# Row maxima of two heads at once in the first attention, and expert inputs copied two tiles ahead in the mixture

## The diff under test

**Attention.** The maxima are computed from three of the six products, 48 rows in place of 96. A second copy of the odd heads' 48 rows is loaded at partitions 64 to 111 (`qo`, `ko`, two buffers, six more transfers of 64 KB a unit). `pe_bm` issues two matmuls, an even head on partitions 0 to 47 and an odd head on 64 to 111, into the two banks of one `bm` buffer, and DVE reduces both with one instruction of 2 x 512 columns. For the banks that this takes, `sc` is cut from two buffers of two banks to two of one bank: scores and exponentials go in pieces of 512 columns. PE's order for each head becomes: two score pieces, one pair of maxima, behind the second head the event, behind heads 0 and 2 the values.

**Experts.** The turn and the copy of the input run two tiles ahead (`xT` in three buffers), the copy-out moves from DVE to ACT, DVE's order becomes copy of n+2, gated n, address n. PE loads one expert number for each tile, between gate-and-up and the next turn; SP loads four row numbers at a time. `xg` has eight buffers.

```diff
--- before.py
+++ after.py
-    BM = 8
+    BM = 4
-    SETS = HG * NT * 2
+    PAIRS = HG // 2 * NT * 2
+    SC = 2 * HG
+    MAX_ROWS = 3 * HD
+    ODD = P // 2
+    STACK = 18
...
+        qo = [sb(f"qo{i}", [ODD + MAX_ROWS, HG // 2, T], BF16) for i in range(2)]
+        ko = [sb(f"ko{i}", [ODD + MAX_ROWS, HG // 2, T], BF16) for i in range(2)]
-        half_max = [sb(f"half_max{i}", [P, HG * NT, 2]) for i in range(2)]
+        half_max = [sb(f"half_max{i}", [P, HG, NT, 2]) for i in range(2)]
...
-        sc = [psum(f"sc{i}", 2 * HALF) for i in range(2)]
+        sc = [psum(f"sc{i}", HALF) for i in range(2)]
-        bm = [psum(f"bm{i}", HALF) for i in range(2)]
+        bm = [ctx.enter_context(nc.psum_tensor(f"bm{i}", [P, 2, HALF], F32)) for i in range(2)]
...
             def pe_bm(pe, n):
-                u, idx = n // SETS, n % SETS
-                h, tile, k = idx // (2 * NT), idx // 2 % NT, idx % 2
+                u, idx = n // PAIRS, n % PAIRS
+                hp, tile, k = idx // (2 * NT), idx // 2 % NT, idx % 2
...
-                    pe.wait_ge(stacked[u % 2], 16 * 12 * (u // 2 + 1))
+                    pe.wait_ge(stacked[u % 2], 16 * STACK * (u // 2 + 1))
                 if n >= 2:
                     pe.wait_ge(max_done, n - 1)
-                pe.matmul(bm[n % 2][:, :], qs[u % RING][0:KROWS, h, tile * P:(tile + 1) * P],
-                          ks[u % RING][0:KROWS, h, k * HALF:(k + 1) * HALF], start=True, stop=True).then_inc(mm_b, 1)
+                pe.matmul(bm[n % 2][:, 0, :], qs[u % RING][0:MAX_ROWS, 2 * hp, tile * P:(tile + 1) * P],
+                          ks[u % RING][0:MAX_ROWS, 2 * hp, k * HALF:(k + 1) * HALF], start=True, stop=True)
+                pe.matmul(bm[n % 2][:, 1, :], qo[u % 2][ODD:ODD + MAX_ROWS, hp, tile * P:(tile + 1) * P],
+                          ko[u % 2][ODD:ODD + MAX_ROWS, hp, k * HALF:(k + 1) * HALF], start=True, stop=True
+                          ).then_inc(mm_b, 1)
 
-            def pe_scores(pe, G, h):
+            def pe_scores(pe, G, h, j):
...
-                n = HG * G + h
+                n = SC * G + 2 * h + j
                 if n >= 2:
                     pe.wait_ge(exp_done, n - 1)
...
-                for j in range(2):
-                    s0 = (2 * sp + j) * P
-                    mm = pe.matmul(sc[n % 2][:, j * HALF:(j + 1) * HALF], ks[u % RING][:, h, s0:s0 + P],
-                                   qs[u % RING][:, h, th * HALF:(th + 1) * HALF], start=True, stop=True)
-                mm.then_inc(mm_c, 1)
+                s0 = (2 * sp + j) * P
+                pe.matmul(sc[n % 2][:, :], ks[u % RING][:, h, s0:s0 + P],
+                          qs[u % RING][:, h, th * HALF:(th + 1) * HALF], start=True, stop=True).then_inc(mm_c, 1)
...
                 for G in range(GROUPS + 6):
...
-                    for half in range(2):
-                        if G < GROUPS:
-                            pe_scores(pe, G, 2 * half)
-                        maxima(2)
-                        if G < GROUPS:
-                            pe_scores(pe, G, 2 * half + 1)
-                        maxima(1)
-                        if half == 0 and G in event:
-                            pe_misc(pe, event[G])
-                        if 0 < G <= GROUPS:
-                            pe_av(pe, G - 1, half)
-                        maxima(1)
+                    for h in range(HG):
+                        if G < GROUPS:
+                            pe_scores(pe, G, h, 0)
+                            pe_scores(pe, G, h, 1)
+                        if pairs:
+                            pe_bm(pe, pairs.pop(0))
+                        if h == 1 and G in event:
+                            pe_misc(pe, event[G])
+                        if h % 2 == 0 and 0 < G <= GROUPS:
+                            pe_av(pe, G - 1, h // 2)
...
-                dve.tensor_reduce(half_max[n // SETS % 2][:, idx // 2, idx % 2:idx % 2 + 1], bm[n % 2][:, :], AX_X, ALU.max
+                dve.tensor_reduce(half_max[u % 2][:, 2 * hp:2 * hp + 2, tile, k], bm[n % 2][:, :, :], AX_X, ALU.max
...
-                act.activation(E[:, G % 2, h, :], sc[n % 2][:, :], ACT.Exp, scale=0.25).then_inc(exp_done, 1)
+                act.activation(E[:, G % 2, h, j * HALF:(j + 1) * HALF], sc[n % 2][:, :], ACT.Exp, scale=0.25
+                               ).then_inc(exp_done, 1)
...
+            def sp_odd(sp, u):
+                hg = u % 2
+                sp.wait_ge(parts_out, 16 * (u // 2 + 1))
+                if u >= 2:
+                    sp.wait_ge(max_done, PAIRS * (u - 1))
+                for dst, w, which in ((qo[u % 2], 0, Q_PARTS), (ko[u % 2], 1, K_PARTS)):
+                    for i, s in enumerate(which[0:MAX_ROWS // HD]):
+                        sp.dma_start(dst[ODD + i * HD:ODD + (i + 1) * HD, :, :],
+                                     d_parts[w, s, hg * 64:(hg + 1) * 64].rearrange("(h o d) t -> o d h t", o=2, d=HD)[1]
                                      ).then_inc(stacked[hg], 16)
...
                 sp_stack(sp, 0)
+                sp_odd(sp, 0)
                 sp_stack(sp, 1)
+                sp_odd(sp, 1)
                 sp_parts(sp, 1)
                 sp_stack(sp, 2)
                 sp_stack(sp, 3)
                 sp_neg(sp, 0)
+                sp_odd(sp, 2)
                 for b in range(B):
                     sp_neg(sp, 2 * b + 1)
+                    if b + 1 < B:
+                        sp_odd(sp, 2 * b + 3)
...
                         sp_stack(sp, 2 * b + 4)
                         sp_stack(sp, 2 * b + 5)
+                        sp_odd(sp, 2 * b + 4)
...
-        XR, YR, GROUP = 6, 6, 16
+    XR, YR, GROUP = 8, 6, 4
-        xT = [sb(f"xT{i}", [P, P]) for i in range(2)]
+        xT = [sb(f"xT{i}", [P, P]) for i in range(3)]
...
+                def expert_of(n):
+                    return nc.values_load_multi_w_load_instructions(
+                        m.expert[0:1, n:n + 1], engines=(mybir.EngineType.PE,), min_val=0, max_val=NE - 1)[1][0]
...
+                experts = {0: expert_of(0)}
                 turn(0)
+                turn(1)
                 for n in range(TILES + 2):
-                    if n % GROUP == 0 and n < TILES:
-                        experts = experts[-2:] + list(nc.values_load_multi_w_load_instructions(
-                            m.expert[0:1, n:n + GROUP], engines=(mybir.EngineType.PE,), min_val=0, max_val=NE - 1)[1])
-                        head = n - len(experts) + GROUP
                     if n < TILES:
-                        gate_up_mm(n, experts[n - head])
+                        gate_up_mm(n, experts[n])
                     if n + 1 < TILES:
-                        turn(n + 1)
+                        experts[n + 1] = expert_of(n + 1)
+                    if n + 2 < TILES:
+                        turn(n + 2)
...
                 copy_in(0)
-                for n in range(TILES + 2):
-                    if n < TILES:
-                        gated(n)
-                    if n + 1 < TILES:
-                        copy_in(n + 1)
-                    if n >= 2:
-                        address(n - 2)
-                        copy_out(n - 2)
+                copy_in(1)
+                for n in range(TILES):
+                    if n + 2 < TILES:
+                        copy_in(n + 2)
+                    gated(n)
+                    address(n)
...
+                def copy_out(n):
...
+                    act.activation(y[n % YR][:, :], y_ps[n % 2][:, 0:P], ACT.Copy).then_inc(y_out, 1)
```

More of the change, by code:

```diff
@@ L301, in _ @@
                 for i in range(4):
-                    pe.matmul(sc[i // 2][:, i % 2 * HALF:(i % 2 + 1) * HALF], QW[i // 2],
-                              xnb[:, i % 2 * HALF:(i % 2 + 1) * HALF], start=True, stop=True).then_inc(mm_a, 1)
+                    pe.matmul(first_qk[i], QW[i // 2], xnb[:, i % 2 * HALF:(i % 2 + 1) * HALF],
+                              start=True, stop=True).then_inc(mm_a, 1)
                 for k in range(len(first_events) - 1):
                     pe_misc(pe, k)
-                for n in range(SETS):
+                for n in range(PAIRS):
                     pe_bm(pe, n)
                 pe_misc(pe, len(first_events) - 1)
-                for n in range(SETS, BM * LEAD):
+                for n in range(PAIRS, BM * LEAD):
                     pe_bm(pe, n)
                 for G in range(GROUPS + 6):
[L312 to L317, removed]
-                    for half in range(2):
-                        if G < GROUPS:
-                            pe_scores(pe, G, 2 * half)
-                        maxima(2)
-                        if G < GROUPS:
-                            pe_scores(pe, G, 2 * half + 1)
-                        maxima(1)
-                        if half == 0 and G in event:
+                    pairs = list(bm_units(G))
+                    for h in range(HG):
+                        if G < GROUPS:
+                            pe_scores(pe, G, h, 0)
```

(40 more changed lines are left out.)

33 lines of the change are left out of this document (16 added, 17 removed).

## The computation

```python
# layer 0: attention over the 1024 positions of each image, 8 heads of 16 channels
w = jnp.einsum('bct,bcs->bts', q * scale, k * scale)       # scale = 16 ** -0.25
w = jax.nn.softmax(w.astype(jnp.float32), axis=-1)
a = jnp.einsum('bts,bcs->bct', w, v)
# layer 2, second part: mixture of 16 experts, the 2 best for each of the 8192 tokens
hid = _silu(x @ wg) * (x @ wu)
acc = acc + ce[:, None] * (hid @ wd)
```

## Baseline

| | |
|---|---|
| runs | 4293.04, 4312.42, 4312.71 us |
| profiled execution, span from first to last instruction | 4303.2 us |
| mean granted clock of TensorE | 0.879 of full speed |
| PE matmul / PE weight load busy | 3438.5 us (80%) / 2128.0 us (49%) |
| DVE / ACT / POOL busy | 3076.0 us (71%) / 1871.6 us (43%) / 1093.0 us (25%) |
| first attention | from about 22 us to 1050 us of the span |
| experts of the mixture | from about 1671 us to 2081 us |

### Its profile

The page is one execution under the profiler, slowest core; times in us unless marked ns, Lnnn a source line. Parts: engine busy times, 40 slices in busy tenths (PEclk is TensorE's granted clock), DMA queues, the critical chain, the costliest instruction groups (busy, mean ns, idle before and its releaser), DMA issues. The chain is left out here.

```text
span 4303.2 us, 131223 instructions
## 1 busy us (share of the span) xinstructions
PE 3438.5 (80%) x54119; PEld 2128.0 (49%) x54119; DVE 3076.0 (71%) x7658; ACT 1871.6 (43%) x4392; POOL 1093.0 (25%) x1947
## 2 busy tenths in 40 slices
PE   5999999997779622777557999999868999999519
PEld 1222222221357511444425778887547788877404
DVE  7777777773856641333567899999778999998377
ACT  1556555565244201222435665555346665554200
POOL 1000111100000274333104554332226543332000
PEclk6999999998889756999757999999859999999559
DMA  6022222200000111111210000000000000000118
GB/s 136 13 39 51 51 51 51 51 5 9 0 1 1 74 51 41 46 50 47 91 53 8 14 9 9 9 9 6 5 7 10 9 14 9 4 9 6 47 50 304
DMA packets 98607, 155.93 MB, mean 36 GB/s; under 512 B 17060, under 2 KB 60969, under 8 KB 97728
## 3 DMA queue, kind: packets, MB, share of 16 engines
q1 hardware_dynamic: 83776, 120.28, 10.8%
q0 software_dynamic: 13088, 23.06, 1.8%
q10 hardware_dynamic: 1152, 4.19, 0.2%
HBM read 103.21 MB, written 45.30 MB: 35 GB/s over the span
## 5 line engine op out<-in xcount | busy, mean ns | idle before, releaser
L2055 ACT ACTIVATE s_E<-s_Y,s_M 128x9 f32<-128x9 f32 (+38 forms) x2048 | 656.5, 392 | 626.4 <-DVE s_M L1968 624.2
L343 DVE TENSOR_REDUCE half_max<-bm 128x1 f32<-128x512 f32 x1024 | 653.2, 684 | 228.8 <-PE bm L264 224.2
L1869 PE MATMUL g_x<-s_ik,s_iqm 128*32 128x1 f32 (+63 forms) x16384 | 673.7, 280 | 25.3 <-DVE g_o L1951 11.6
L455 ACT ACTIVATE E<-sc 128x1024 f32<-128x1024 f32 x512 | 521.0, 1024 | 358.9 <-PE sc L278 348.1
L1963 DVE SCALAR_TENSOR_TENSOR s_Y<-s_Y,g_x 128x9 f32<-128x9 f32 (+38 forms) x2048 | 576.4, 281 | 47.3 <-PE g_x L1869 1.2
L1881 PE MATMUL g_p<-mats,s_E 128*128 128x128 f32 x3072 | 450.0, 284 | 43.2 <-ACT s_E L2055 39.5
L264 PE MATMUL bm<-ks,qs 96*128 96x512 bf16 x1024 | 416.3, 409 | 74.7 <-DVE half_max L343 43.8
L1869 PEld LDWEIGHTS g_x<-s_ik,s_iqm 128*32 128x32 f32 x16384 | 392.3, 116 | 151.1 <-issue 74.8
L1881 PEld LDWEIGHTS g_p<-mats,s_E 128*128 128x128 f32 x3072 | 340.2, 144 | 110.7 <-ACT s_E L2055 65.7
L264 PEld LDWEIGHTS bm<-ks,qs 96*128 96x128 bf16 x1024 | 99.2, 97 | 551.1 <-DVE half_max L343 455.5
L1968 DVE TENSOR_REDUCE s_M<-s_Y 128x4 f32<-128x8 f32 (+56 forms) x512 | 350.8, 685 | 0.2
(11 more groups left out here) (353 smaller groups left out, 5155.2 us busy)
## 6 DMA issues: line engine op xcount, KB each, us to landing
e_spread<-d_gate SPq DMA_DIRECT2D x64, 512.0 KB, 6.1
d_parts<-parts SPq DMA_DIRECT2D x8, 1536.0 KB, 5.9
qs<-d_parts SPq DMA_DIRECT2D x96, 128.0 KB, 8.4
ks<-d_parts SPq DMA_DIRECT2D x96, 128.0 KB, 12.2
me_xg<-d_xs SPq DMA_DIRECT2D x144, 65.0 KB, 1.8
mc_yb<-d_ys SPq DMA_DIRECT2D x8, 1024.0 KB, 5.5
resid<-in_x SPq DMA_DIRECT2D x8, 512.0 KB, 8.3
rden<-d_den POOLq DMA_DIRECT2D x16, 256.0 KB, 3.8
```

The source lines that it names most:

```text
L343: dve.tensor_reduce(half_max[n // SETS % 2][:, idx // 2, idx % 2:idx % 2 + 1], bm[n % 2][:, :], AX_X, ALU.max).then_inc(max_done, 1)
L455: act.activation(E[:, G % 2, h, :], sc[n % 2][:, :], ACT.Exp, scale=0.25).then_inc(exp_done, 1)
L1869: mm = pe.matmul(x_ps[u % 3][32 * b:32 * (b + 1), rho % 2, 0:n + 1], iqm[n // WINDOW % 2][:, b, x0:x0 + D, :], s.ik[:, b, rho, 0:n + 1], s ...
L2055: act.activation(E[:, m % 2, rho, 0:m + 1], Y[:, D * (m % YR) + rho, 1:2 + m], ACT.Exp, bias=M[:, D - 1 + D * m + rho:D + D * m + rho]).th ...
```

## On the chip

The kernel now needs 4.4% less time.

The changed kernel takes **4117.04 us** (median of 4 runs, 4108.03 to 4120.59) against 4307.60 of the kernel before: ratio 0.9563, 95% interval 0.9542 to 0.9585, so 190 us less. The profiled execution has a span of 4106.3 us, its clock is 0.882 (0.879 before).

The account below looks back on a forecast made before the run. Bounds: PE's order in attention, with DVE right behind; in the experts a chain, plus load breaks every 16 tiles. Steady groups -70, last ten +14, start 0, experts -71 make -127: 4312.4 to 4185 us, range 4145 to 4260.

Parts of the forecast that it names:

- the load for each tile adds 1.10 and 0.29: Experts, PE's sequencer: one-number load 1.10 us plus 0.29 for the number, giving 2.27 us a tile and -71 us.
- above what any engine has to do: Experts: the sequencer's 2.27 us a tile exceeds every engine's busy time, PE 2.06, DVE 0.96, ACT 0.72.
- The walk: Attention, steady groups: the chain through two single score banks lasts 3.19 us a half group, 6.38 a group.
- Events of 38 us: Attention, 118 steady groups: extra work in some groups, partly hidden in PE's hole, adds 38 us.
- I leave 10 us for all: Attention, steady groups: allowance of 10 us for reciprocals waiting on denominators and PE waiting behind them.
- The last groups: Attention, last ten groups, without maxima: 5.74 us a group against 4.32, a loss of 14 us.
- The start: Attention before group 0: faster reductions gain 9 us, eaten by SP's queue; 0, bounds -8 and +8.
- are ready by 82 and queue behind them: Start: unit 0's maxima, ready by 82 us, queue behind stacks 2 and 3, which end at about 103.
- (a): Attention: a pair's two matmuls run one behind the other; +52 us, 4237; chance 0.15.
- (b): Attention: half-array tiles need no mode switch; -21 us, 4164; chance 0.08.
- (c): Attention: steady groups gain nothing, as events, odd transfers and DVE's turns fill the room; 7.39 us a group, 4255; chance 0.10.
- (d): Experts: the register load waits for PE's queued matmuls and holds the turns; 3.4 us a tile, +163, 4348; chance 0.05.

Follow-up runs that it names:

- experiment 5: The changed kernel with a second load of one expert number for each tile, its value not used: 4201.88 us, ratio 0.9751 to the kernel before.
- Experiments 3 to 5: In order: changed kernel loading 16 expert numbers at a time, 4183.01 us; kernel before loading one number a tile, 4249.12 us; changed kernel making each load twice, 4201.88 us.
- Experiment 6: The changed kernel with two pairs of maxima behind heads 1 and 3 and none behind heads 0 and 2: 4084.60 us, ratio 0.9475.
- 9: The changed kernel with SP issuing the second stack of an image's query inputs one unit later: 4075.64 us, ratio 0.9479 to the kernel before.
- 7: The changed kernel with the odd copy of unit 2b+4 issued ahead of the stack of 2b+5: 4119.12 us, ratio 0.9559 to the kernel before.

## Looking back

### Why the prediction was wrong

**Experts, the term that failed.** It is "the load for each tile adds 1.10 and 0.29". 1.10 us is the row of a load of 16 numbers, and I took it for a load of one without a bound beside it. A load of one is 0.39 us, and in that lies the size of the miss: with it the tile falls below what PE needs, and PE, not its sequencer, sets the time. My form of the sum for the sequencer holds with it: 0.83 + 0.39 + 0.29 + 0.05 = 1.56 against 1.61 from experiment 5. The second slip is that 2.27 us is "above what any engine has to do", with PE's busy 2.06 us a tile as its floor. The busy time counts the tail of each matmul, and some of those tiles ran at a lower clock (0.92 in the mean); counted from start to start, as I did for the attention, two long and seven short matmuls are 1.635 us, and PE is the bound. Experiments 3 to 5 show both: a full sequencer gives 2.21 us, a starved one 8 us every 16 tiles. Of the experts' -171 us, 56 are the single loads alone, 4183 - 4305 + 24 = -98 all its other edits, the copy two ahead among them, and 17 only come with both. Some 9 us of it come at the start, from the attention's end to the first gate-and-up (624.6 us against 633.6).

**Attention, steady groups: right but for one term.** The walk gave 6.38 us and the trace 6.41; a mode switch was taken as 0.09, and scores to pair is 607.84 - 607.30 - 0.22 = 0.32 us, that is 0.22 and 0.10. ACT's piece, taken as 0.50, comes every 0.495. Experiment 6, which takes a pair and a switch (0.23 + 0.09) off each half's chain, gives 5.77 us, walked as 5.74. Events of 38 us became 49. The term that failed is "I leave 10 us for all" for the reciprocal: it took 37. It was too small even for the kernel before, where the same stall cost 21 us: I priced the 9.6 us of waiting and not the reductions, pairs and scores behind it, nor the lower clock that follows (0.72 from 612 to 618 us before). The change then adds 16: the wait grows from 1.6 to 4.7 us an image, as the denominators' way through DRAM is 1.8 us longer in the mean and the groups are 1 us shorter. That it is the second stack in this way, and not the place of the odd heads' transfers, is shown by 9 (no wait) against 7 (29.0 us); without the stall the 118 groups are at 805.1, where the forecast had 801.

**The last groups** took 52.4/9 = 5.82 us each, forecast 5.74: this part was right.

**The start** gained 12.6 us (first exponential at 104.9 in place of 117.5), forecast 0. The step that failed is that the maxima of unit 0 "are ready by 82 and queue behind them", for which the prediction has no working. SP's row of them and of the parts:

```profile
70.50 0.39 SPq L533 DMA_DIRECT2D d_parts<-parts  x1
...
84.69 2.77 SPq L542 DMA_DIRECT2D ks<-d_parts  x6
96.88 0.30 SPq L563 DMA_DIRECT2D d_max<-neg_max  x1
```

Parts 1 go out at 70.5 (I said 72), but the maxima are ready only at 96.9, as the first reduction starts at 59.1 and one comes every 1.13 us, and by then the stacks are nearly through: the DMA engines move 147 GB/s from 85 to 95 us, 92 from 95 to 105 and none in the 10 us after. So the faster reductions count in full, 9.6 us from 106.43; the rest is the way back, 8.1 us to the first exponential in place of 11.1, and why it is shorter is not shown.

**The rivals.** (a) falls: the two matmuls of a pair start together. (b) falls: the switches are there. (c) held for a part: the stall takes 37 us and the events 49, but the mean group is 842.4/118 = 7.14 us and not back at 7.39. (d) falls: loads run beside queued matmuls and a tile is 1.64 us. The Trainium skill (TensorEngine Tiling, Tiling Modes, Key Properties) says that a change of mode drains the engine; the trace agrees, with 0.10 us each time. The figure for four row tiles in the Trainium skill (TensorE: Matmul & The Clock Gate, Part 3) would, as an estimate, have added 14 us. No such cost is seen: from a pair's start to the values behind it is 0.32 us (609.19, 609.51), as from a single score piece to the pair behind it, and the pair's reduction begins 0.43 us after the pair's start (607.84, 608.27), as a single matmul's reader does (0.42 in the earlier trace rows).

### What to carry to other kernels

A row of another size is a bound, not a price: look for what its duration grows with before a sum hangs on it, and put the two ends into the range. Count an engine's floor from start to start of its queued instructions, not from busy time. Price a wait by what stands behind it: compare a step that has the wait with the same step where it is absent, which here gives 21 us for 9.6. When a loop gets shorter, a way through DRAM that is placed by counting steps gets relatively later: move its reader a step back. That was worth 40 us here, of which some 21 stood in the kernel before already.

### What was not expected of the hardware

A register load of one number takes 0.30 to 0.49 us and of 16 numbers 1.10 to 1.29, and it is hidden beside matmuls that are already queued: with 0.39 + 0.29 us of it in each tile PE has no gap. A break of 4.9 us in PE's work costs 2.8 us more afterwards at the lower clock.
